# A macaron block on eight cores: value products moved from ahead of the second transpositions to between head 0's scores, the GpSimd and ScalarE weight work moved back, zero matmuls at the transpositions

## The chip, the cores and the metric

The kernel runs on all 8 NeuronCores of one Trainium2 chip (two dies of four cores). Each core works alone: there is no exchange between cores. The metric is the device time of one execution, in microseconds, and that is the time of the slowest core. PE is TensorE, DVE is VectorE, ACT is ScalarE, POOL is GpSimd, SP is the queue from which all transfers are issued.

## The reference

One macaron block over x of shape (2, 1024, 128): half a feed-forward layer, causal attention with 16 heads of 64 and rotary positions, half a feed-forward layer.

```python
x = x + 0.5 * ffn(layernorm(x))      # token shift: xr = mu_r*x + (1-mu_r)*x_prev, xk likewise
x = x + attn(layernorm(x))           # q, k with rotary positions, causal softmax, out @ wo.T + bo
x = x + 0.5 * ffn(layernorm(x))
# ffn:  sigmoid(xr @ W_r.T) * (square(relu(xk @ W_k.T)) @ W_v.T)
# attn: softmax(q k^T / 8) v, heads joined, then the output projection
```

## The kernel before

Four cores share one batch row. Every core computes the first feed-forward layer and the keys for all 1024 tokens, but queries, outputs and the last layer only for its own 264 (256 and a halo row per block). Tokens come in three groups: g = 0 is a small tile of halo rows, g = 1 and g = 2 are four tiles of 128 tokens each. The order on each engine is written out by hand, and semaphores join the engines.

**The front** (to about 36 to 42 us). `transpose_group(0, g)` (L816) turns the normalised tokens, ScalarE copies them out (`operands`, L481 to L487), then TensorE runs `project_keys` (L832, L833), `project_gates` (L841, L842) and `project_values` (L850). ScalarE does ReLU (L504) and sigmoid (L509), VectorE squares (L638) and updates the residual: L647 multiplies, L650 adds to X, L603 and L606 take the statistics. GpSimd turns variances into scales (`norm_scale`, L395 and L398), VectorE normalises (L611), and `transpose_group(1, g)` turns the result. ScalarE and VectorE split it into two parts for products at float32 precision (L526, L527, L668, L670). The weights are split likewise: ScalarE rounds them into heads (L499, four quads of 512 columns, waiting for `weights_loaded`), GpSimd subtracts for the rests (`weight_rests`, L425).

**Value products.** The value and output weights of a head are multiplied into one 128 x 128 matrix, kept in `VO`. GpSimd first subtracts the first column from all others (L415, L417, L421: `value_weights_ready` reaches 3), then TensorE forms 16 products in four quads (L872) in PSUM banks 4 and 5, and ScalarE copies each quad out (L521, `vo_ready`). The weights lie in `wvo`, a view into the second half of `parts_k`, which the rounded keys of quad 1 overwrite later.

**The first units.** `project(g, u, half)` (L902) projects queries (u = 0) and two halves of keys for quads 0 and 1. VectorE multiplies by the rotary tables (`products`, L688; it waits for the tables and for all four weight rests), GpSimd adds (`rotate`, L451), ScalarE rounds (`round_unit`, L545), GpSimd subtracts (L455). One unit, (0, 2), is added by TensorE (L1006) and subtracted by VectorE (L698) instead. SP stores queries to DRAM (`stack_queries`, L328), loads them again and stacks the keys of each head (`stack_keys`, L358, L361): head by head, in one queue.

**The heads.** `first_scores` (L916, mask L927), the maximum per query (`begin_max` on ScalarE L553, `maximum` on VectorE L712, transposed by L956, reduced by L717, turned back by `max_rows` L962, spread by L727), `second_scores` (L940), exponentials on ScalarE (L562), weighted tokens (L978) and `project_out` (L995). A head's parts take turns in five score banks. After head 15 the second feed-forward layer runs on the core's own tokens; `keep_busy(17, 4)` (L822) multiplies zeros ahead of it.

What sets the order around the change: GpSimd does the value subtraction between its first `norm_scale` calls and those of the second normalisation, ScalarE does the four weight heads between `operands` and the first ReLU, TensorE does all value products between `project_values(2)` and `transpose_group(1, 0)`.

Of the kernel before, what the change touches and what calls it, by code (L numbers as in the profile page):

```python
# [107 lines left out]
def macaron(nc, x_in, halo_in, w_in, b_in, wv_in, wo_in, bv_in, bo_in, rope_k_in, rope_q_in, wr_t, wk_t, wv_t, mu_in,  # L108
            mask_in, tiles_in, first_in, out):
    ctx = ExitStack()  # L110
    with ctx:
# [271 lines left out]
        def _(pool):  # L383
            pool.memset(ones[:, :], 1.0).then_inc(keys_ones_set, 1)
# [5 lines left out]
                               pattern=[[-1, P]], channel_multiplier=1).then_inc(identity_ready, 1)  # L390

# [9 lines left out]
            for g in range(3):  # L401
# [4 lines left out]
            pool.memset(filler[:, :].bitcast(F32), 0.0).then_inc(filler_set, 1)  # L406
# [6 lines left out]

            pool.wait_ge(value_weights_loaded, 48)
            pool.tensor_copy(wv_first[:, :], wvo[:, 0, :, 0]).then_inc(value_weights_ready, 1)  # L415
            pool.wait_ge(value_weights_ready, 1)
            pool.tensor_tensor(wvo[:, 0, :, :], wvo[:, 0, :, :],  # L417
                               wv_first[:, :].unsqueeze(2).to_broadcast([DK, H, E]),
                               ALU.subtract).then_inc(value_weights_ready, 1)
            pool.wait_ge(value_weights_ready, 2)  # L420
            pool.tensor_copy(wvo[:, 0, :, 0], bv[:, :]).then_inc(value_weights_ready, 1)  # L421
# [36 lines left out]
            for unit in FIRST_UNITS:  # L458
                if unit != QUICK_UNIT:
                    rotate(*unit)  # L460
# [15 lines left out]
        def _(act):  # L476
# [20 lines left out]
            act.wait_ge(weights_loaded, 32)  # L497
            for g in range(QUADS):
                act.activation(ws[:, 0, g, :], w_raw[:, g * 4 * P:(g + 1) * 4 * P],  # L499
                               ACT.Copy).then_inc(weight_heads_ready, 1)  # L500
# [15 lines left out]
            gates(1)  # L516
            relu_of_keys(2)
            gates(2)
            for g in range(QUADS):
                act.wait_ge(vo_summed, g + 1)  # L520
                act.activation(VO[:, QUAD * g:QUAD * (g + 1), 0:E],  # L521
                               PS[:, 4 + g % 2, :].rearrange("p (h e) -> p h e", e=E), ACT.Copy).then_inc(vo_ready, 1)
# [48 lines left out]
            for unit in FIRST_UNITS[:-2]:  # L571
                round_unit(*unit)
            begin_max(0)
            round_unit(*FIRST_UNITS[-2])
# [232 lines left out]
        def _(pe):  # L807
# [15 lines left out]

            pe.wait_ge(identity_ready, 1)
            for g in range(3):
                transpose_group(0, g)
# [48 lines left out]
            for g in range(3):  # L875
                transpose_group(1, g)
# [296 lines left out]
```

## Time and profile before

| | us |
|---|---|
| median of 3 runs | 181.19 (180.35 to 181.95) |
| the profiled execution, device time | 182.71 |
| its span, slowest core (core 2) | 180.8 |
| its spans, all cores | 173.5 to 180.8 |
| busy on core 2: PE / PE weight loads | 152.9 / 132.4 |
| busy on core 2: DVE / ACT / POOL | 117.1 / 61.9 / 66.5 |

Busy time is a sum over stages with different limits, so it doesn't say what bounds a stage. The windows view gives busy time and the granted TensorE clock by stretch (1.00 is 2.4 GHz, 0.50 is 1.2 GHz; before the first change that it records it shows 1.00). The chain of waits follows the work that ended last back to the start. The timeline lists instructions in order, with the idle time of the engine before each and what ended it.

### The profile page before, as it was taken

The numbers are of one execution on the slowest core, as the hardware profiler recorded it, in microseconds if no ns is written. First come the engines' busy times: TensorE is split into PE (matmuls) and PEld (weight loads), VectorE is DVE, ScalarE is ACT, GpSimd is POOL, SyncE is SP. The second block draws the span as 40 slices with busy tenths as digits, with TensorE's granted clock in tenths as the row PEclk, the third lists the DMA queues.
The fourth block names the chain that finished last, engine by engine and source line by source line (L and its number), as shares of the span: only waits on it lengthen the run. The fifth ranks groups of instructions, "written<-read, shape, count | busy, mean of one in ns | idle before, by whom it ended". The sixth has DMA issues, their size and how long they took to land.

```text
span 180.8 us, 3016 instructions; the slowest of 8 cores (173.5 to 180.8 us)
## 1 busy us (share of the span) xinstructions
PE 152.9 (85%) x992; PEld 132.4 (73%) x992; DVE 117.1 (65%) x344; ACT 61.9 (34%) x139; POOL 66.5 (37%) x82
## 2 busy tenths in 40 slices
PE   0079946988875578999999999999999999999891
PEld 0063735977532466998999999999999999998561
DVE  1661595818967387457897889896777666744432
ACT  3046120250341345413434613535444233334011
POOL 5330575261958526430559630828500000000100
PEclk9999996555999555569999999999999999999999
DMA  3999940000259997559988699975696920000001
GB/s 82 196 234 187 399 144 5 0 0 0 68 125 229 228 223 153 153 129 234 226 195 220 134 231 221 224 189 141 144 202 148 207 44 4 0 0 4 0 0 30
DMA packets 12852, 24.21 MB, mean 134 GB/s; under 512 B 2731, under 2 KB 8982, under 8 KB 12453
## 3 DMA queue, kind: packets, MB, share of 16 engines
q1 hardware_dynamic: 12837, 24.02, 57.6%
q8 instruction: 8, 0.13, 0.3%
q14 instruction: 7, 0.06, 0.1%
HBM read 8.93 MB, written 2.43 MB: 63 GB/s over the span
## 4 chain that ended last, share of the span: by engine, by line
PE 69%; DVE 13%; DMA 7%; SPq 3%; issue 3%; POOL 3%; ACT 1%; DVEq 0%
PE PS L978 22%; PE PS L940 8%; PE PS L916 7%; PE PS L995 6%; PE PS L902 5%; PE PS L872 4%; PE PS L956 3%; DVE X L650 3%; DMA X<-in_x 3%; DMA KS<-parts_k 3%; DVE early L712 2%; DVE rt L688 2%; PE PS L822 2%; PE PS L816 2%; PE PS L962 2%
## 5 line engine op out<-in xcount | busy, mean ns | idle before, releaser
L978 PE MATMUL PS<-early,XN 128*128 128x264 f32 (+7 forms) x256 | 47.1, 320 | 0.0
L712 DVE TENSOR_TENSOR early<-PS,early 128x231 f32<-128x231 f32 (+6 forms) x112 | 32.8, 293 | 13.0 <-PE PS L927 5.8
L978 PEld LDWEIGHTS PS<-early,XN 128*128 128x128 f32 x256 | 38.7, 196 | 2.0
L916 PE MATMUL PS<-QS,KS 128*128 128x264 f32 (+7 forms) x128 | 28.7, 330 | 3.1 <-DMA KS<-parts_k 3.1
L451 POOL TENSOR_TENSOR rt<-rt 128x512 f32<-128x512 f32 (+1 forms) x22 | 23.3, 1082 | 19.4 <-DVE rt L688 19.4
L562 ACT ACTIVATE early<-PS 128x496 f32<-128x496 f32 (+1 forms) x48 | 21.0, 502 | 15.2 <-PE PS L940 15.2
L916 PEld LDWEIGHTS PS<-QS,KS 128*128 128x128 f32 x128 | 22.3, 216 | 3.7 <-issue 3.5
L688 DVE SCALAR_TENSOR_TENSOR rt<-PS,b_all,rope_k 128x512 f32<-128x512 f32 x32 | 22.2, 743 | 1.9 <-PE PS L902 1.6
L455 POOL TENSOR_TENSOR parts_k<-rt,parts_k 128x512 f32<-128x512 f32 x14 | 17.5, 1273 | 8.8 <-ACT parts_k L545 8.8
L553 ACT ACTIVATE early<-PS 128x264 f32<-128x264 f32 x16 | 6.3, 391 | 41.1 <-PE PS L927 41.1
L940 PE MATMUL PS<-QB,KB 67*128 67x264 f32 (+7 forms) x128 | 18.8, 292 | 0.4 <-DVE QB L727 0.4
L940 PEld LDWEIGHTS PS<-QB,KB 67*128 67x128 f32 x128 | 17.3, 208 | 0.6 <-issue 0.6
L902 PE MATMUL PS<-xs,ws 128*128 128x512 f32 x48 | 15.3, 444 | 1.5 <-DVE rt L688 1.5
L995 PE MATMUL PS<-VO,Y 128*88 128x130 f32 x96 | 15.4, 284 | 0.8 <-ACT Y L569 0.5
L470 POOL TENSOR_TENSOR var_eps<-mv,eps 88x3 f32<-88x3 f32 x1 | 0.2, 190 | 42.0 <-DVE mv L788 42.0
L717 DVE TENSOR_REDUCE neg_max<-PS 88x3 f32<-88x384 f32 x16 | 8.8, 552 | 8.8 <-PE PS L956 8.8
L742 DVE SCALAR_TENSOR_TENSOR XQ<-PS,recip,XQ 88x128 f32<-88x128 f32 x48 | 13.8, 341 | 1.0 <-POOL XQ L466 0.5
L816 PE MATMUL PS<-ident,XN 128*128 128x128 f32 (+2 forms) x18 | 4.7, 414 | 9.8 <-DVE XN L611 9.6
L902 PEld LDWEIGHTS PS<-xs,ws 128*128 128x128 f32 x48 | 9.1, 211 | 3.9 <-DVE rt L688 2.6
L995 PEld LDWEIGHTS PS<-VO,Y 128*88 128x88 f32 x96 | 11.0, 158 | 1.2 <-issue 0.6
L927 PE MATMUL PS<-mask_bf,ident_bf 128*128 128x66 bf16 (+3 forms) x80 | 11.2, 208 | 0.0
L816 PEld LDWEIGHTS PS<-ident,XN 128*128 128x128 f32 (+2 forms) x18 | 3.4, 215 | 10.5 <-issue 7.9
(104 smaller groups left out, 208.0 us busy)
## 6 DMA issues: line engine op xcount, KB each, us to landing
KS<-parts_k SPq DMA_DIRECT2D x64, 128.0 KB, 3.9
KB<-parts_k SPq DMA_DIRECT2D x32, 128.0 KB, 3.7
q_scratch<-parts_q SPq DMA_DIRECT2D x16, 132.0 KB, 2.5
QS<-q_scratch SPq DMA_DIRECT2D x8, 264.0 KB, 4.0
rope_k<-in_rope_k SPq DMA_DIRECT2D x1, 2048.0 KB, 18.7
QB<-q_scratch SPq DMA_DIRECT2D x4, 264.0 KB, 4.9
rt<-in_w SPq DMA_DIRECT2D x1, 1024.0 KB, 7.8
rope_q<-in_rope_q SPq DMA_DIRECT2D x1, 528.0 KB, 13.0
```

The lines of the kernel that those rows point to most:

```text
L451: pool.tensor_tensor(place[:, 2 * half, :], place[:, 2 * half, :], place[:, 3 - 2 * half, :], ALU.add).then_inc(sums_ready, 1)
L455: pool.tensor_tensor(unit_parts(g, u, 2 + half), place[:, 2 * half, :], unit_parts(g, u, half), ALU.subtract).then_inc(part_rests_ready, 1)
L562: act.activation(PT[:, h % 2, PART_START[part]:PART_START[part] + n], PS[:, bank_of(h, part), 0:n], ACT.Exp).then_inc(exps_ready, 1)
L688: dve.scalar_tensor_tensor(out=rt[:, n % 2, 2 * half + k, cols], in0=PS[:, fill_bank(fill), cols], scalar=b_all[:, g, what:what + 1], in1= ...
L712: dve.tensor_tensor(place, PS[:, bank_of(h, part), start:start + cols_of(b)], place, ALU.max).then_inc(max_steps, 1)
L742: dve.scalar_tensor_tensor(out=XQ[:, t, :], in0=bank[:, t, 0:E], scalar=recip[:, h % 2, t:t + 1], in1=XQ[:, t, :], op0=ALU.mult, op1=ALU.a ...
L816: done = pe.transpose(PS[:, g, k * P:k * P + width], XN[rows, t, :], ident[rows, 0:width])
L902: done = pe.matmul(place, weights[:, a, :], tokens[:, b, :], start=(n == 0), stop=(n == 2))
L916: pe.matmul(bank[:, start:start + cols_of(b) + extra(b)], KS[:, slot, b * P:(b + 1) * P], QS[:, h % Q_RING, b * PITCH - extra(b):], start= ...
L940: done = pe.matmul(bank[:, start:start + cols_of(b) + extra(b)], KB[:, slot, b * P:(b + 1) * P], QB[:, h % Q_RING, b * PITCH - extra(b):], ...
L978: done = pe.matmul(PS[:, Y_BANK, b * PITCH:NQ], XN[:, b, :], PT[:, h % 2, col:col + cols_of(b)], start=(b == 0), stop=(b == PARTS[2][-1][0]))
L995: done = pe.matmul(PS[0:QT, out_bank(h), t * OUT_PITCH:(t + 1) * OUT_PITCH], Y[:, h % 2, t * QT:(t + 1) * QT], VO[:, h, :], start=True, st ...
```

## The change

Five things move, and nothing that is computed changes.

- GpSimd sets the filler first of all, and `ones` after the identity. The value subtraction moves from ahead of the second normalisation's scales to behind `rotate(0, 0)` and `rotate(0, 1)`.
- ScalarE's weight heads move from ahead of the first ReLU to behind `gates(1)` (quads 0 and 1) and `gates(2)` (quads 2 and 3).
- The value products move from ahead of `transpose_group(1, 0)` to behind the last first unit (quads 0 and 1), behind head 0's first scores (quad 2) and behind the transposition of its maximum (quad 3); they use PSUM banks 3 and 4, and TensorE waits for all four copies before head 1's first scores.
- ScalarE's copies of the value products move behind the rounding of unit (1, 0): quads 0 and 1 ahead of `begin_max(0)`, 2 and 3 behind it.
- Zero matmuls of 512 columns: eight ahead of the first transposition, five behind the halo tile's; ten, three and three behind those of the second round.

```diff
--- before.py
+++ after.py
@@ -381,13 +381,14 @@
 
         @block.gpsimd
         def _(pool):
-            pool.memset(ones[:, :], 1.0).then_inc(keys_ones_set, 1)
+            pool.memset(filler[:, :].bitcast(F32), 0.0).then_inc(filler_set, 1)
             pool.memset(ident[:, :], 0.0).then_inc(constants_set, 1)
             pool.memset(neg_half[:, :], -0.5).then_inc(constants_set, 1)
             pool.memset(eps[:, :], EPS).then_inc(constants_set, 1)
             pool.wait_ge(constants_set, 3)
             pool.affine_select(out=ident[:, :], in_=ident[:, :], compare_op=ALU.not_equal, fill=1.0, base=0,
                                pattern=[[-1, P]], channel_multiplier=1).then_inc(identity_ready, 1)
+            pool.memset(ones[:, :], 1.0).then_inc(keys_ones_set, 1)
 
             def norm_scale(n, g, tiles, rows):
                 cols = slice(tiles[0], tiles[-1] + 1)
@@ -403,22 +404,12 @@
 
 
             pool.wait_ge(normalized, 3)
-            pool.memset(filler[:, :].bitcast(F32), 0.0).then_inc(filler_set, 1)
             pool.memset(XT3[:, 0:1], 0.0).then_inc(before_first_set, 1)
             pool.memset(VO[:, :, E:E + 2], 0.0).then_inc(constants_set, 1)
             pool.wait_ge(constants_set, 4)
             pool.memset(VO[0:1, :, E:E + 1], 1.0).then_inc(aux_set, 1)
 
 
-
-            pool.wait_ge(value_weights_loaded, 48)
-            pool.tensor_copy(wv_first[:, :], wvo[:, 0, :, 0]).then_inc(value_weights_ready, 1)
-            pool.wait_ge(value_weights_ready, 1)
-            pool.tensor_tensor(wvo[:, 0, :, :], wvo[:, 0, :, :],
-                               wv_first[:, :].unsqueeze(2).to_broadcast([DK, H, E]),
-                               ALU.subtract).then_inc(value_weights_ready, 1)
-            pool.wait_ge(value_weights_ready, 2)
-            pool.tensor_copy(wvo[:, 0, :, 0], bv[:, :]).then_inc(value_weights_ready, 1)
 
             def weight_rests(g):
                 pool.wait_ge(weight_heads_ready, g + 1)
@@ -455,9 +446,18 @@
                     pool.tensor_tensor(unit_parts(g, u, 2 + half), place[:, 2 * half, :],
                                        unit_parts(g, u, half), ALU.subtract).then_inc(part_rests_ready, 1)
 
-            for unit in FIRST_UNITS:
-                if unit != QUICK_UNIT:
-                    rotate(*unit)
+            rotate(0, 0)
+            rotate(0, 1)
+            pool.wait_ge(value_weights_loaded, 48)
+            pool.tensor_copy(wv_first[:, :], wvo[:, 0, :, 0]).then_inc(value_weights_ready, 1)
+            pool.wait_ge(value_weights_ready, 1)
+            pool.tensor_tensor(wvo[:, 0, :, :], wvo[:, 0, :, :],
+                               wv_first[:, :].unsqueeze(2).to_broadcast([DK, H, E]),
+                               ALU.subtract).then_inc(value_weights_ready, 1)
+            pool.wait_ge(value_weights_ready, 2)
+            pool.tensor_copy(wvo[:, 0, :, 0], bv[:, :]).then_inc(value_weights_ready, 1)
+            for unit in FIRST_UNITS[3:]:
+                rotate(*unit)
             for h in range(H):
                 if h - 1 in UNIT_AT:
                     rotate(*UNIT_AT[h - 1])
@@ -494,10 +494,6 @@
 
             for g in range(3):
                 operands(g)
-            act.wait_ge(weights_loaded, 32)
-            for g in range(QUADS):
-                act.activation(ws[:, 0, g, :], w_raw[:, g * 4 * P:(g + 1) * 4 * P],
-                               ACT.Copy).then_inc(weight_heads_ready, 1)
             def relu_of_keys(g):
                 act.wait_ge(keys_ready, g + 1)
                 n = BLOCKS if g == 0 else CHUNK
@@ -514,12 +510,15 @@
             relu_of_keys(1)
             gates(0)
             gates(1)
+            act.wait_ge(weights_loaded, 32)
+            for g in range(2):
+                act.activation(ws[:, 0, g, :], w_raw[:, g * 4 * P:(g + 1) * 4 * P],
+                               ACT.Copy).then_inc(weight_heads_ready, 1)
             relu_of_keys(2)
             gates(2)
-            for g in range(QUADS):
-                act.wait_ge(vo_summed, g + 1)
-                act.activation(VO[:, QUAD * g:QUAD * (g + 1), 0:E],
-                               PS[:, 4 + g % 2, :].rearrange("p (h e) -> p h e", e=E), ACT.Copy).then_inc(vo_ready, 1)
+            for g in range(2, QUADS):
+                act.activation(ws[:, 0, g, :], w_raw[:, g * 4 * P:(g + 1) * 4 * P],
+                               ACT.Copy).then_inc(weight_heads_ready, 1)
             for g in range(3):
                 n = BLOCKS if g == 0 else CHUNK
                 act.wait_ge(transposed, 3 + g + 1)
@@ -570,7 +569,16 @@
 
             for unit in FIRST_UNITS[:-2]:
                 round_unit(*unit)
+            def copy_value_products(g):
+                act.wait_ge(vo_summed, g + 1)
+                act.activation(VO[:, QUAD * g:QUAD * (g + 1), 0:E],
+                               PS[:, 3 + g % 2, :].rearrange("p (h e) -> p h e", e=E), ACT.Copy).then_inc(vo_ready, 1)
+
+            copy_value_products(0)
+            copy_value_products(1)
             begin_max(0)
+            copy_value_products(2)
+            copy_value_products(3)
             round_unit(*FIRST_UNITS[-2])
             begin_max(1)
             for h in range(H):
@@ -821,9 +829,13 @@
                 for _ in range(count):
                     pe.matmul(PS[:, bank, :], filler[:, 0:P], filler[:, :], start=True, stop=True)
 
+            pe.wait_ge(filler_set, 1)
+            keep_busy(8, 7)
             pe.wait_ge(identity_ready, 1)
-            for g in range(3):
-                transpose_group(0, g)
+            transpose_group(0, 0)
+            keep_busy(5, 7)
+            transpose_group(0, 1)
+            transpose_group(0, 2)
 
             def project_keys(g):
                 cols = GROUP_COLS[g]
@@ -863,17 +875,23 @@
             project_values(2)
 
 
-            pe.wait_ge(value_weights_ready, 3)
-            for g in range(QUADS):
+            transpose_group(1, 0)
+            keep_busy(10, 4)
+            transpose_group(1, 1)
+            keep_busy(3, 4)
+            transpose_group(1, 2)
+            keep_busy(3, 4)
+
+            def value_products(g):
+                if g == 0:
+                    pe.wait_ge(value_weights_ready, 3)
                 if g >= 2:
                     pe.wait_ge(vo_ready, g - 1)
                 for k in range(QUAD):
                     h = QUAD * g + k
-                    done = pe.matmul(PS[:, 4 + g % 2, k * E:(k + 1) * E], wvo[:, 0, h, :], wvo[:, 1, h, :],
+                    done = pe.matmul(PS[:, 3 + g % 2, k * E:(k + 1) * E], wvo[:, 0, h, :], wvo[:, 1, h, :],
                                      start=True, stop=True)
                 done.then_inc(vo_summed, 1)
-            for g in range(3):
-                transpose_group(1, g)
 
             def project(g, u, half, h=0):
                 fill = 2 * unit_no(g, u) + half
@@ -1013,12 +1031,16 @@
                     if unit == (1, UNIT_Q) and half == 1:
                         sum_quickly()
                     project(*unit, half)
+            value_products(0)
+            value_products(1)
             pe.wait_ge(mask_ready, 2)
             pe.wait_ge(quick_rests_ready, 2)
-            pe.wait_ge(vo_ready, QUADS)
             for part in range(3):
                 first_scores(0, part)
+            value_products(2)
             transpose_max(0)
+            value_products(3)
+            pe.wait_ge(vo_ready, QUADS)
             first_scores(1, 0)
             max_rows(0)
             first_scores(1, 1)
@@ -1053,7 +1075,6 @@
             project_out(H - 2)
             weigh_tokens(H - 1, (1, 2))
             project_out(H - 1)
-            pe.wait_ge(filler_set, 1)
             keep_busy(17, 4)
 
 
```

## Rows read from the trace of the kernel before

**Rows 1.** Spans of the cores: us, mean granted TensorE clock.

```profile
core 2: 180.8 us, clock 0.896
...
core 7: 175.5 us, clock 0.912
```

**Rows 2.** Windows of core 2: busy us of each engine, granted clock, DMA share, GB/s.

```profile
60.00:70.00 10.00, 7.96 (x41) 7.35 (x41) 7.38 (x20) 4.58 (x8) 3.08 (x4) 0.50 1.04 223
...
100.00:160.00 60.00, 59.77 (x500) 57.30 (x498) 46.87 (x145) 24.19 (x59) 15.43 (x15) 1.00 0.64 142
```

**Rows 3.** Chain that ended last, core 2: start us, us, what.

```profile
20.59 3.30 DVE X L650
...
25.03 2.05 DVE X L650
...
30.96 7.12 PE PS L872 x32
...
169.04 3.67 PE PS L822 x17
```

**Rows 4.** Chain that ended last, core 5, GpSimd's value subtraction.

```profile
22.42 4.15 POOL parts_k L417
```

**Rows 5.** Timeline of core 2, TensorE: start, us, line, shapes, count [idle before, releaser].

```profile
9.91 2.38 PE L816 MATMUL PS<-ident,XN 128*128 128x128 f32 x8 [1.94 <-DVE XN L611]
...
12.90 2.05 PE L832 MATMUL PS<-early,ffn_w 128*128 128x512 f32 x2
...
19.86 1.47 PE L850 MATMUL PS<-ffn_w,early 128*8 128x128 f32 x10
21.17 1.02 PE L832 MATMUL PS<-early,ffn_w 128*128 128x512 f32 x2
...
22.89 0.38 PE L841 MATMUL PS<-ffn_w,early 128*128 128x128 f32 x2
```

**Rows 6.** Timeline of core 5, from the value products to the first rotary product.

```profile
26.88 3.89 PE L872 MATMUL PS<-parts_k 64*128 64x128 f32 x32 [0.81 <-POOL parts_k L421]
...
28.82 0.67 DVE L647 SCALAR_TENSOR_TENSOR XN<-PS,XN 128x512 f32<-128x512 f32 x1
...
29.53 0.69 DVE L650 TENSOR_TENSOR X<-X,XN 128x512 f32<-128x512 f32 x1
...
32.46 0.66 PE L816 MATMUL PS<-ident,XN 128*128 128x128 f32 x4 [1.53 <-DVE XN L611]
...
37.09 1.29 DVE L688 SCALAR_TENSOR_TENSOR rt<-PS,b_all,rope_q 128x264 f32<-128x264 f32 x3 [0.66 <-PE PS L902]
```

**Rows 7.** Timelines: first rotary product of cores 2 and 7, core 7's first projection.

```profile
42.62 1.69 DVE L688 SCALAR_TENSOR_TENSOR rt<-PS,b_all,rope_q 128x264 f32<-128x264 f32 x4 [0.65 <-PE PS L902]
...
36.45 1.69 DVE L688 SCALAR_TENSOR_TENSOR rt<-PS,b_all,rope_q 128x264 f32<-128x264 f32 x4 [0.65 <-PE PS L902]
...
12.25 2.05 PE L832 MATMUL PS<-early,ffn_w 128*128 128x512 f32 x2
```

**Rows 8.** Timeline of core 2 from 50 to 70 us, GpSimd and TensorE.

```profile
49.73 2.50 POOL L455 TENSOR_TENSOR parts_k<-rt,parts_k 128x512 f32<-128x512 f32 x2
...
56.16 0.96 PE L902 MATMUL PS<-xs,ws 128*128 128x512 f32 x3 [0.36 <-DVE rt L688]
60.21 0.75 PE L916 MATMUL PS<-QS,KS 128*128 128x264 f32 x2 [3.09 <-DMA KS<-parts_k]
...
64.07 0.87 PE L956 MATMUL PS<-ident,early 128*88 128x128 f32 x3 [1.42 <-DVE early L712]
...
65.85 0.31 PE L962 MATMUL PS<-ident,neg_max 88*3 88x88 f32 x1 [0.41 <-DVE neg_max L717]
```

**Rows 9.** Timeline of core 0, first scores of head 4.

```profile
80.84 0.50 PE L916 MATMUL PS<-QS,KS 128*128 128x264 f32 x2 [0.31 <-DMA KS<-parts_k]
```

**Rows 10.** ScalarE's weight heads on core 5 (timeline); a window of core 2.

```profile
16.96 2.19 ACT L499 ACTIVATE ws<-rt 128x512 fp32r<-128x512 f32 x4 [4.64 <-DMA b_all<-in_b]
...
26.00:27.00 1.00, 0.00 (x0) 0.00 (x0) 1.00 (x1) 0.00 (x0) 0.52 (x1) 1.00 0.04 4
```

## Prediction

> **What bounds the kernel now.** I read the spans of all cores first: core 7 has 175.5 us, core 2 has 180.8 and is the slowest [rows 1], and the slowest is the metric. The profiled execution took 182.71 us as a whole, so 1.9 us lie around its span; the three runs shown have a median of 181.19, 1.5 us below this execution.
>
> Second, the windows. From 100 to 160 us TensorE is busy 59.77 of 60 us at the full granted clock [rows 2]: the head loop is bound by TensorE, and the change touches nothing in it. Between 60 and 70 us the clock is 0.50 while TensorE is 80% busy. In the first 20 us durations tell the clock: two 512-column products take 2.05 us at 12.90 and 1.02 at 21.17 [rows 5]. TensorE starts at the lower of its two levels, 1.2 GHz, and reaches 2.4 GHz between the two.
>
> Third, the moment when VectorE starts the first rotary product (L688, rope_q): 42.62 on core 2, 36.45 on core 7 [rows 7]. Span minus this moment is 138.2 and 139.1. From here to the end the cores need nearly the same time; what differs is the front. A microsecond saved before L688 is a microsecond of span, unless something behind it is not tied to it.
>
> Fourth, the front itself, from the chain that ended last on core 2 [rows 3]: VectorE's residual addition L650, 3.30 us for an 8-row tile and 2.05 for the next, then 32 value products, 7.12 us. Ahead of these stand the projections at the low clock [rows 5].
>
> **The change, part by part.**
>
> *Zero matmuls at the start.* The filler is set first on GpSimd, so eight products run on a TensorE that is idle before, and five more behind the halo tile's transposition. No row shows one there; the nearest, the last stage's fillers, are 17 in 3.67 us, 0.216 each [rows 3], so an estimated 0.43 at half clock: 3.4 us for eight, 2.1 for five. Core 2's gap ahead of the x transpositions is 1.94 us [rows 5], so at half clock the five cost 0.2, at full nothing. What they may give: the clock is up when the projections begin. By rows at full clock the TensorE chain then is four 512-column products 1.72 (21.17 to 22.89), gates of the halo and of the first group 0.44 + 1.78 (4 and 16 products, 0.11 each, as in the 0.22 that a pair behind 22.89 takes), values of both 1.47, keys of the last group 1.72, its gates 1.78, its values 1.1 (eight of the ten of the 1.47) [rows 5]: 10.0 us. It starts where L832 starts, 12.90 on core 2 and 12.25 on core 7 [rows 5, 7], less 0.4 for faster transpositions: the last values end at 22.5 and 21.85. If the clock stays low until it rises now, keys and gates take 6.96 (12.90 to 19.86) instead of 3.94: 3.0 us more. That is the other bound; I take the full clock, since thirteen dense products are added where TensorE idled.
>
> *GpSimd's value subtraction behind two rotations.* It takes 4.15 us on core 5 [rows 4], where the next scale is queued behind it; on core 2 it holds L650: 3.30 us for 8 rows, where 128 rows take 0.69 on core 5 [rows 3, 6]. In the front nothing waits for it any more. At its new place it follows the rests of keys half 1, which end at 52.23 on core 2 (49.73 + 2.50), and ends near 56.4; the value products come at 57.1 (56.16 + 0.96) [rows 8]. Its cost there is nothing; the cover is the wait for the first keys, up to 60.21, and past that each microsecond would be paid. Behind it on GpSimd the rotations of quad 1 come some 1.5 us later; their stores to DRAM stand on SP behind four heads of key transfers anyway.
>
> *ScalarE's weight heads behind the gates.* 2.19 us of copies, which begin at 16.96 on core 5 when the biases land [rows 10], no longer stand ahead of the first ReLU. Two of the four (1.1 us) now stand ahead of the last group's ReLU: 16.96 + 1.1 + 0.6 = 18.7 on core 5, while that group's gates keep TensorE until about 20 to 21. Hidden, with some 2 us of cover; these copies are the next thing to be late.
>
> *Value products out of the front.* They are 7.12 us on core 2 and 3.89 at full clock on core 5, where part of them lay under the normalisation [rows 3, 6]. The second transpositions now wait for VectorE alone. Ten, three and three zero products fill their waits: 2.2 us of fillers in a wait of 3.6 (28.82 to 32.46 on core 5) [rows 6]. At half clock they overrun it by 0.7.
>
> *From the last values to L688.* Core 5 has little stall here: 28.82 to 37.09, 8.3 us [rows 6], for residual, statistics, scale, normalisation, transpositions, splitting and the first projection. That gives L688 at 30.8 on core 2 (saves 11.8: span 169.0) and 30.15 on core 7 (saves 6.3: span 169.2). The tables are there by then: the transfers are at 0.04 of the DMA engines at 26 us on core 2 [rows 10]. Both cores meet near 169.1.
>
> *Value products among the scores.* A quad is a fourth of 3.89 or of 7.12: 0.97 or 1.78 us [rows 3, 6]. Quads 0 and 1 (1.9) lie in the 3.09 us in which TensorE waits for keys. Quad 2 lies in the 1.42 us ahead of the maximum's transposition at 64.07 [rows 8]. Quad 3, ScalarE's copy of 0.60 and head 1's first scores (0.75 at half clock) then stand ahead of the row maxima, which come at 65.85 now: at full clock 64.07 + 0.44 + 0.97 + 0.60 + 0.5 = 66.6, +0.7; at half 64.07 + 0.87 + 1.78 + 0.60 + 0.75 = 68.1, +2.2. Queued behind TensorE's wait for the copies are the scores of heads 0 and 1; queued behind the copies on ScalarE are the rounding of keys (1,1), the begin of head 1's maximum and the exponentials. Against that, TensorE no longer idles for 3 us ahead of 60, so the clock may stay up there and the first heads run faster. That can't run ahead far: on core 0, head 4's scores wait for keys that SP issues in a chain tied to L688, and TensorE waited only 0.3 us for them [rows 9]. So this part lies between -0.7 (that wait and a little more) and +2.5 (the cold price and a late exponential table); I take +0.5, nearer to the full clock because the idle time ahead of the fall is filled.
>
> Sum: 169.1 + 0.5 + 1.9 = **171.5 us**, 11.2 below this execution's 182.71 and 9.7 below the median.
>
> **Rivals.**
> 1. *The early clock stays low.* 3.0 us more: 174.5. For it: TensorE was busy from 9.91 on and the clock was still low at 12.90 [rows 5]. Against: dense products now start some 8 us earlier. 0.18.
> 2. *The insert among the scores costs its cold price.* The clock falls near 60 us all the same: 171.5 + 2 = 173.5. For it: 10 us at 80% busy did not lift the clock [rows 2]. Against: what preceded the fall was a wait of 3.09 us, which is filled. 0.22.
> 3. *Another subtraction holds the residual addition.* The later quad weights (L425) still run on GpSimd between the scales. Core 2's second L650 took 2.05 for 0.69 [rows 3, 6], which is 1.4 more, with the value subtraction over by then: 172.9. Against: on core 5 none was held. 0.10. The Trainium skill, "SBUF — State Buffer", Practical consequences, states that a VectorE instruction with two SBUF inputs and a GpSimd instruction that reads SBUF exclude each other; core 2's rows agree with it.
> 4. *The front's gain isn't carried*, since a transfer not tied to L688 sets the scores: 176 to 181 if half or more is lost. The idle DMA engines at 26 us speak against it. 0.05.
> 5. *The biases come late* (slower than before). ScalarE now waits for them between two ReLUs, and GpSimd's first weight rest stands ahead of the scale of the first group. From their landing to L688 it is about 1.1 + 0.6 + 0.7 + 1.1 + 8.3 = 11.8 us; they decide the front from a landing at 19 us on, and the kernel is slower than before from 31 on (11.8 ahead of 42.62). They land at 16.96 on core 5. 0.03.
>
> **The numbers.** My forecast has 0.42. The range of 168.5 to 176.0 reaches up over rivals 1, 2 and 3, alone or two together, and down to a front 2.5 us better with the scores' insert at its lower bound. About 1% is what a measurement here can tell from no change. Faster by over 1% takes my case, rivals 1 to 3 and most of 4: 0.94; within 1% 0.03; slower 0.03.
>
> **What the profile would show.** L832 on 512 columns at the pair price of 1.02 from the start; L650 under 0.75 on every core; no L872 ahead of the second transpositions; L688 near 30 on all cores; span minus L688 at 138 to 140; a granted clock of 1.00 from 57 to 75. The forecast is wrong if L688 comes later than 33, or if head 1's scores come over 2 us later against L688 than before.

## The result and the profile after

The changed kernel takes **175.29 us** (median of 4 runs, 174.93 to 176.18) beside 181.49 (180.35 to 181.95) for the kernel before on the same chip: ratio 0.966, 95% interval 0.957 to 0.975. It is faster, and the time lies inside the forecast range, but 3.8 us above the figure of 171.5. Of the 9.7 us that were forecast 6.2 came (181.49 − 175.29); a good third is missing. Times here are medians of all runs, while the ratios, the mean spans and the time of experiment 5 leave out slow runs, in which one die shows a lower clock and takes longer (there, one of 193.79 us).

The profiled execution took 174.93 us. The spans of all cores (us, mean granted clock), which answer to [rows 1]:

```profile
core 0: 170.2 us, clock 0.949
core 1: 170.7 us, clock 0.950
core 2: 169.7 us, clock 0.950
core 3: 171.7 us, clock 0.930
core 4: 172.9 us, clock 0.951
core 5: 172.5 us, clock 0.926
core 6: 171.0 us, clock 0.940
core 7: 173.1 us, clock 0.951
```

Cores 0 and 2 are at 170, close to the 169.6 of the forecast (169.1 + 0.5). The metric is the slowest core, and that one is 3 us longer. In the changed kernel the keys are L844 and L845 (L832 and L833 before), the residual addition is L658 (L650), a weight rest L416 (L425), the first rotary product L696 (L688), the value products L892 and their copy L574, the scores L934, the maximum's transposition and rows L974 and L980, a zero product L830. Timelines of the front, first core 0, then core 7 (they answer to [rows 5] to [rows 7]; lines between those shown are left out, here and below):

```profile
11.04 1.10 PE L844 MATMUL PS<-early,ffn_w 128*128 128x512 f32 x2
17.69 1.97 DVE L658 TENSOR_TENSOR X<-X,XN 128x512 f32<-128x512 f32 x1
30.56 1.69 DVE L696 SCALAR_TENSOR_TENSOR rt<-PS,b_all,rope_q 128x264 f32<-128x264 f32 x4 [0.26 <-PE PS L920]
...
12.17 2.06 PE L844 MATMUL PS<-early,ffn_w 128*128 128x512 f32 x2
14.02 1.91 PE L845 MATMUL PS<-early,ffn_w 128*128 128x512 f32 x2
20.83 1.97 DVE L658 TENSOR_TENSOR X<-X,XN 128x512 f32<-128x512 f32 x1
20.99 1.25 POOL L416 TENSOR_TENSOR ws<-rt,ws 128x512 fp32r<-128x512 f32 x1
33.69 1.69 DVE L696 SCALAR_TENSOR_TENSOR rt<-PS,b_all,rope_q 128x264 f32<-128x264 f32 x4 [0.25 <-PE PS L920]
```

Two things are to be seen. Core 0 has the first key products at 2.4 GHz (1.10 a pair), core 7 at 1.2 GHz (2.06): cores 0, 1, 2 and 5 are like the one (they have the early clock), 3, 4, 6 and 7 like the other. And L658 takes 1.97 us on both, as on all eight cores, instead of 0.69 [rows 6], with GpSimd's weight rest of 1.25 us beside it.

The windows of core 7 (columns as in [rows 2]) and its timeline show what became of the clock among the first scores, with the line of core 7 before that corresponds to 58.06 last:

```profile
50.00:55.00 5.00, 3.10 (x26) 2.64 (x24) 2.62 (x8) 1.59 (x3) 2.62 (x3) 0.89 1.04 226
55.00:60.00 5.00, 4.31 (x20) 3.62 (x19) 2.05 (x5) 2.57 (x5) 1.40 (x2) 0.50 1.03 234
60.00:65.00 5.00, 4.19 (x21) 3.53 (x21) 3.77 (x10) 2.97 (x6) 3.59 (x4) 0.50 0.46 117
65.00:70.00 5.00, 5.00 (x22) 4.68 (x22) 2.30 (x6) 2.11 (x4) 2.48 (x3) 0.50 0.54 137
70.00:75.00 5.00, 4.76 (x40) 4.50 (x39) 3.65 (x11) 1.07 (x3) 1.44 (x2) 0.90 1.09 228
```

```profile
48.10 2.05 PE L892 MATMUL PS<-parts_k 64*128 64x128 f32 x16
50.97 0.47 PE L934 MATMUL PS<-QS,KS 128*128 128x264 f32 x2 [0.82 <-DMA KS<-parts_k]
55.30 2.07 PE L892 MATMUL PS<-parts_k 64*128 64x128 f32 x8
58.06 0.78 PE L934 MATMUL PS<-QS,KS 128*128 128x264 f32 x2 [0.69 <-ACT VO L574]
58.74 0.34 PE L980 MATMUL PS<-ident,neg_max 88*3 88x88 f32 x1
...
58.73 0.76 PE L916 MATMUL PS<-QS,KS 128*128 128x264 f32 x2
```

The first two quads fill the wait for the keys as planned: 0.82 us of it is left, where it was 3.09 [rows 8]. The clock falls at about 54 us all the same, quad 3 costs 2.07 us for eight products, and the row maxima come 25.05 us behind L696 (58.74 − 33.69), where core 2 had 23.23 before (65.85 − 42.62, [rows 7, 8]) and core 7 23.53 (59.98 − 36.45).

### The profile page after: what moved, and what is told of

It is laid out like the page before. It is cut to its first block, busy times and chain, and to the rows that moved or that the text cites. A ratio compares the mean times of both kernels' runs of the same rounds, so it can differ in the third digit from the quotient of the medians.

```text
span 173.1 us, 3074 instructions; the slowest of 8 cores (169.7 to 173.1 us)
## 1 busy us (share of the span) xinstructions
PE 155.0 (90%) x1021; PEld 127.6 (74%) x1021; DVE 113.9 (66%) x344; ACT 61.6 (36%) x139; POOL 66.2 (38%) x82
## 4 chain that ended last, share of the span: by engine, by line
PE 68%; DVE 12%; DMA 7%; POOL 5%; SPq 3%; issue 3%; ACT 1%; DVEq 0%; POOLq 0%
PE PS L996 22%; PE PS L958 8%; PE PS L934 8%; PE PS L1013 7%; PE PS L920 5%; PE PS L974 4%; DMA KS<-parts_k 3%; DMA X<-in_x 2%; DVE early L720 2%; PE PS L830 2%; POOL rstd L399 2%; DVE X L658 2%; PE PS L945 2%; DVE bn L611 2%; PE PS L862 1%
## 5 line engine op out<-in xcount | busy, mean ns | idle before, releaser
L996 PE MATMUL PS<-early,XN 128*128 128x264 f32 (+7 forms) x256 | 46.4, 316 | 0.0
L996 PEld LDWEIGHTS PS<-early,XN 128*128 128x128 f32 x256 | 38.0, 193 | 2.0
L934 PE MATMUL PS<-QS,KS 128*128 128x264 f32 (+7 forms) x128 | 27.6, 321 | 1.5 <-DMA KS<-parts_k 0.8
L696 DVE SCALAR_TENSOR_TENSOR rt<-PS,b_all,rope_k 128x512 f32<-128x512 f32 x32 | 22.2, 743 | 1.9 <-PE PS L920 1.6
L934 PEld LDWEIGHTS PS<-QS,KS 128*128 128x128 f32 x128 | 21.3, 208 | 2.2 <-ACT VO L574 1.0
L958 PEld LDWEIGHTS PS<-QB,KB 67*128 67x128 f32 x128 | 17.3, 208 | 0.6 <-issue 0.6
L920 PE MATMUL PS<-xs,ws 128*128 128x512 f32 x48 | 14.7, 421 | 1.9 <-DVE rt L696 1.9
L830 PE MATMUL PS<-filler 128*128 128x512 bf16 x48 | 14.3, 447 | 1.1 <-POOL filler L384 1.1
L920 PEld LDWEIGHTS PS<-xs,ws 128*128 128x128 f32 x48 | 7.8, 189 | 4.9 <-DVE rt L696 4.2
L446 POOL TENSOR_TENSOR parts_q<-rt,parts_q 128x264 f32<-128x264 f32 x8 | 5.8, 744 | 12.5 <-ACT parts_q L544 12.5
```

The costliest lines, as they stand in the source:

```text
L446: pool.tensor_tensor(unit_parts(g, u, 2 + half), place[:, 2 * half, :], unit_parts(g, u, half), ALU.subtract).then_inc(part_rests_ready, 1)
L696: dve.scalar_tensor_tensor(out=rt[:, n % 2, 2 * half + k, cols], in0=PS[:, fill_bank(fill), cols], scalar=b_all[:, g, what:what + 1], in1= ...
L830: pe.matmul(PS[:, bank, :], filler[:, 0:P], filler[:, :], start=True, stop=True)
L920: done = pe.matmul(place, weights[:, a, :], tokens[:, b, :], start=(n == 0), stop=(n == 2))
L934: pe.matmul(bank[:, start:start + cols_of(b) + extra(b)], KS[:, slot, b * P:(b + 1) * P], QS[:, h % Q_RING, b * PITCH - extra(b):], start= ...
L958: done = pe.matmul(bank[:, start:start + cols_of(b) + extra(b)], KB[:, slot, b * P:(b + 1) * P], QB[:, h % Q_RING, b * PITCH - extra(b):], ...
```

## The experiments

Where a difference is near 1 us, the mean span over the eight cores tells it better than the time, which hangs on the slowest core; both are given. The changed kernel has a mean span of 171.4 to 171.5. The ratios are to the kernel before, run on the same chip; it took 181.3 to 181.95 us in these rounds, so half a microsecond between two experiments' times says nothing. L696 and what is counted from it are read from one profiled execution of each kernel. The low stretch is the time for which the granted clock is at 0.50 among the first scores.

**1. Without the start's zero products.**

```diff
-            keep_busy(8, 7)
-            keep_busy(5, 7)
```

> The changed kernel without the eight and the five zero matmuls at the start. In the changed kernel four cores (0, 1, 2, 5) ran the first 512-column key products in 1.10 and 1.02 us a pair, four (3, 4, 6, 7) in 2.0 to 2.06, and the first rotary product came at 30.6 to 31.0 on the former and at 31.8 to 33.8 on the latter. Theory A: the zero matmuls lift the clock on some cores only, and the slowest core, which is one of the others, sets the time. Then here all eight cores show about 2.05, cores that had the fast pair lose 2 to 3 us, and the time grows only by 0.5 to 1.5 us, to about 176 to 177. Theory B: the zero matmuls bring the result most of the 3.0 us that the prediction gave them: 178 or more.

176.39 us, ratio 0.972 (0.968 to 0.977); mean span 173.0 to 173.5. All eight cores now show 2.05 a pair at the first keys, and L696 starts at 32.75 to 33.41, where it was 30.55 to 33.79. So the start fillers do lift the clock, but on half of the cores; the time sees about 1.1 us of it, the mean core 1.8 (1.2 up to L696, the rest behind it).

**2. Fourteen instead of eight at the start.**

```diff
-            keep_busy(8, 7)
+            keep_busy(14, 7)
```

> The changed kernel with fourteen zero matmuls instead of eight ahead of the first transposition, so that TensorE has no gap up to about 6.6 us. Theory A: with the gap filled the clock is up on all eight cores when the key products begin, pairs take 1.0 to 1.1 us everywhere, the first rotary product comes at about 30.6 to 31.5 on all cores, and the slowest core gains 1.5 to 3 us: 172.5 to 174. Theory B: the clock rises but falls again between the fillers and the key products on some cores, as on cores 3 and 6 of the changed kernel (it fell at 7.5 and 10.5 us there): some cores still show 2 us and the time stays within 1 us of 175.3.

174.82 us, ratio 0.964 (0.959 to 0.968); mean span 170.7 to 171.6, no certain gain. The timeline of core 3 says why:

```profile
6.25 1.25 PE L830 MATMUL PS<-filler 128*128 128x512 bf16 x5
8.32 0.66 PE L824 MATMUL PS<-ident,XN 128*128 128x128 f32 x4 [0.82 <-DVE XN L619]
9.58 0.66 PE L824 MATMUL PS<-ident,XN 128*128 128x128 f32 x4 [0.61 <-DVE XN L619]
...
10.84 1.75 PE L844 MATMUL PS<-early,ffn_w 128*128 128x512 f32 x2
```

The five zero products behind the halo's transposition take 1.25 us (2.31 on core 7 of the changed kernel): the clock is up at 6.25, now on all eight cores. Then TensorE waits 0.82 and 0.61 us for VectorE, and the first keys run at 1.75. Four of eight cores (2, 3, 4 and 6) fall back in this way; on the other four the keys run at 1.10 behind the same two transpositions.

**3. The first weight rest behind the scale of the first group** (`weight_rests(0)` and the `norm_scale` after it change places).

> The changed kernel with GpSimd's first weight rest behind the scale of the first token group instead of ahead of it. In the changed kernel the residual addition on 128 rows takes 1.97 us on all eight cores beside a weight rest of 1.25 us, and 0.69 us without one. Theory A: the rest holds the addition, and the front pays 1.3 us for it on every core: here the first such addition takes about 0.7 us, the first rotary product comes 1.0 to 1.3 us earlier, and the time is about 174.2. Theory B: what follows the addition waits for something else (gates of the last group on TensorE, about 23.5 us): the addition shortens, the last values come no earlier, and the time stays at 175.3.

175.22 us, ratio 0.963 (0.956 to 0.969); mean span 170.7 to 171.2. Timeline of core 7:

```profile
20.11 0.69 DVE L658 TENSOR_TENSOR X<-X,XN 128x512 f32<-128x512 f32 x1
...
23.32 3.03 POOL L416 TENSOR_TENSOR ws<-rt,ws 128x512 fp32r<-128x512 f32 x2
```

The first addition of 128 rows is back at 0.69 on every core, so the weight rest had held it (on core 3 the second one takes 1.83 now). L696 comes 1.1 us earlier in the mean (30.74 for 31.82), but span minus L696 grew from 139.65 to 140.09, and the low stretch lasts 20 us on six cores, where in the changed kernel it was 17 on seven: of 1.1 us the mean span keeps about 0.5, and the slowest core nothing that can be measured.

**4. The value work back in the front** (subtraction, products and copies; the rest of the change kept).

> The changed kernel with the value work put back: GpSimd's value subtraction ahead of the second scales, all value products and their copies ahead of the second transpositions. The zero matmuls and ScalarE's late weight heads stay. Theory A: the value work out of the front is the greatest part of the gain (4 to 6 of the 6 us): 179 to 181, with the first rotary product 5 to 7 us later on the slowest cores and the stage from there to the end 1 to 1.5 us shorter. Theory B: the clock and the weight heads brought most of it: 176 to 177.5.

183.52 us, ratio 1.012 (1.005 to 1.018): no gain is left, and the time is rather 1% above that of the kernel before; mean span 174.1 to 178.0. Cores of this kernel differ by 11 us. Timelines of core 1 (span 181.0, the first three lines) and core 6 (170.0, the last one); the products are L884 here, a zero product L829:

```profile
20.23 3.29 DVE L657 TENSOR_TENSOR X<-X,XN 128x512 f32<-128x512 f32 x1
...
27.34 7.19 PE L884 MATMUL PS<-parts_k 64*128 64x128 f32 x32
34.67 4.45 PE L829 MATMUL PS<-filler 128*128 128x512 bf16 x10
...
22.58 3.89 PE L884 MATMUL PS<-parts_k 64*128 64x128 f32 x32 [1.58 <-POOL parts_k L421]
```

Core 1 pays the addition held by the subtraction (3.29), products and fillers at the low clock (7.19 and 4.45); core 6 meets none of the three. Moving the value work is so worth some 8 us of the time and 4.6 of the mean span, and it is worth more to the time because it takes the dear case away from the slowest cores. Part of the dear case are the ten zero products, which were kept here and cost 4.45 us on core 1 where they took 2.33 at full clock (core 7 of the changed kernel). Behind L696 this kernel needs 138.0 us in the mean, 1.6 less than the changed one.

**5. GpSimd's subtraction alone back in the front.**

> The changed kernel with GpSimd's value subtraction alone back ahead of the second scales; the products stay among the scores. Theory A: the subtraction (4.15 us) on GpSimd is what held the residual addition and the second scales, so most of the 8 us that the value work gave comes from moving it off GpSimd's front: rope_q 2 to 4 us later, time 177.5 to 179.5. Theory B: TensorE's 7.12 us of products ahead of the second transpositions were the gain, the subtraction alone hides under keys and gates: rope_q at most 1 us later, time 175.3 to 176.3.

178.10 us (177.56 to 180.04), ratio 0.986 (0.975 to 0.996); mean span 174.7 to 175.8; L696 at 33.0 to 36.1. On cores 3 and 4 it holds the addition (3.73 and 3.60 us); on the others it stands ahead of the scales, as on core 0:

```profile
20.97 3.60 POOL L417 TENSOR_TENSOR parts_k<-parts_k,wv_first 64x2048 f32<-64x2048 f32 x1
...
25.63 1.27 DVE L620 TENSOR_SCALAR XN<-X,mv,rstd 8x128 f32<-8x128 f32 x1 [5.84 <-POOL rstd L399]
```

VectorE's normalisation waits 5.84 us for a scale that is queued behind it. L696 is 2.8 us later in the mean (34.58 for 31.82), and it and the time lie in theory A's ranges. That most of the 8 us are the subtraction's holds for the mean span only, where it costs 3.7 of the 4.6 us; of the time it is 2.8 (178.10 − 175.29), and what is left of the 8 comes with the products.

**6. ScalarE's four weight heads back ahead of the first ReLU.**

> The changed kernel with ScalarE's four weight heads (2.19 us) back ahead of the first ReLU. Theory A: once the clock is up early the first key products end at 13.0 us on such cores, before the biases have landed (the heads began at 14.12 on core 0 of the kernel before), so the heads would now hold ReLU, square and values: the front gets 1 to 3 us longer, rope_q 32 to 35, time 176.3 to 178. Theory B: the copies hide under keys and gates as they did before, and only GpSimd's rests start sooner: rope_q within 0.4, time 175.0 to 175.7.

176.66 us, ratio 0.972 (0.968 to 0.976); mean span 172.2 to 173.0. Timeline of core 7 (the addition is L655):

```profile
12.65 1.02 PE L842 MATMUL PS<-early,ffn_w 128*128 128x512 f32 x2
...
15.84 2.19 ACT L499 ACTIVATE ws<-rt 128x512 fp32r<-128x512 f32 x4 [3.46 <-DMA b_all<-in_b]
17.94 0.64 ACT L504 ACTIVATE early<-PS 128x8 f32<-128x8 f32 x2
...
21.19 1.25 POOL L416 TENSOR_TENSOR ws<-rt,ws 128x512 fp32r<-128x512 f32 x1
...
21.28 1.71 DVE L655 TENSOR_TENSOR X<-X,XN 128x512 f32<-128x512 f32 x1
```

The keys are done at 13.7, and ReLU waits until 17.94 for a transfer and the copies that wait for it. This comes only with the early clock; a core that is still at 1.2 GHz (core 2, L696 at 32.43) loses nothing by it, and neither does core 5, which has the early clock and copies from 12.30 on. The addition is held here too, 1.71 to 1.97 us on all cores.

**7. Without the zero products at the second transpositions** (`keep_busy` 10, 3 and 3 removed).

> The changed kernel without the ten, three and three zero products at the second transpositions. Theory A: they keep TensorE at 2.4 GHz through the waits for VectorE (1.5 us and more each); without them the granted clock falls ahead of the first projections on most cores, rope_q comes 0.5 to 1.5 us later and the time is 175.8 to 176.8. Theory B: these waits are too short to lower the clock, and the fall at 47 to 54 us is not theirs: rope_q within 0.3 us, time 175.0 to 175.6, or a little below where the fillers overran their waits on cores with a low clock.

176.46 us, ratio 0.974 (0.969 to 0.980); mean span 172.6 to 173.3. The granted clock falls at 24 to 28.5 us on all cores and is back at 34 to 39, as it did in the kernel before (down at 26 to 35 us, back at 38 to 46); L696 comes 1.0 us later in the mean, and span minus L696 is 140.5, with a low stretch of 20 us on all eight cores. So theory A holds, and part of its loss lies behind L696.

**8. Eleven more zero products among the first scores.**

```diff
             value_products(1)
+            pe.wait_ge(products_ready, 2 * (FIRST_FILLS - 2))
+            keep_busy(4, 6)
...
             value_products(2)
+            keep_busy(4, 6)
             transpose_max(0)
             value_products(3)
+            pe.wait_ge(products_ready, 2 * (FIRST_FILLS - 1))
+            keep_busy(3, 7)
```

> The changed kernel with eleven more zero products: four in the wait for the first keys, four behind quad 2 and three behind quad 3. Theory A: the granted clock falls at 47 to 54 us because TensorE waits in pieces there; filled, it stays 1.00 up to 75, span minus rope_q falls from 139.4 to 137.5 to 138.5 and the time to 173.8 to 174.6. Theory B: the fall is not tied to these waits, the zero products run at 0.43 each and push head 0's maximum back: span minus rope_q 139.5 to 141, time 175.3 to 176.5.

173.99 us, ratio 0.958 (0.955 to 0.962); mean span 170.1 to 170.9. The windows of core 7:

```profile
50.00:55.00 5.00, 4.89 (x32) 3.15 (x32) 3.44 (x9) 1.90 (x4) 0.36 (x2) 1.00 1.05 230
55.00:60.00 5.00, 3.21 (x24) 2.52 (x23) 3.71 (x10) 3.61 (x8) 3.73 (x4) 0.86 0.84 186
...
65.00:70.00 5.00, 5.00 (x28) 4.76 (x28) 2.27 (x8) 0.39 (x1) 1.45 (x2) 0.61 0.84 180
```

The fall is put off to 57 to 62 us and the low stretch cut from 17 (or 24, core 5) to 7 to 10 us. Span minus L696 is 138.6 in the mean instead of 139.65. The time is theory A's, the clock is not: it isn't held to 75. The waits did lower it; the next fall follows the next stretch in which TensorE waits (3.21 of 5 us busy).

**9. All four quads ahead of head 0's scores** (on ScalarE the copies of quads 2 and 3 go ahead of `begin_max(0)` too).

```diff
-            value_products(0)
-            value_products(1)
+            for g in range(QUADS):
+                value_products(g)
...
-            value_products(2)
             transpose_max(0)
-            value_products(3)
```

> The changed kernel with all four quads of value products, and their copies, ahead of head 0's first scores. Theory A: quad 3 and its copy stand between the maximum's transposition and the row maxima and cost their cold price there (about 2 us at half clock); ahead of the scores they lie in the wait for the first keys: span minus rope_q falls by 0.5 to 1.5, time 174.0 to 174.9. Theory B: the later heads wait for keys that are issued in a chain tied to rope_q, or the quads now overrun the wait for keys by what they gave: span minus rope_q within 0.4 of 139.3, time 175.0 to 175.8.

174.03 us, ratio 0.958 (0.951 to 0.964); mean span 169.7 to 170.5, span minus L696 138.6. The row maxima come 23.58 us behind L696 on core 7 (55.98 − 32.40), against 25.05. Thirty-two products take 3.89 us where the wait for keys was 3 us, and that is cheaper than quads 2 and 3 in the chain of the scores, where they took 1.16 and 2.07 us on core 7.

**10. All four quads ahead, and the waits behind them filled,** with eight zero products ahead of the maximum's transposition and three ahead of the row maxima.

> All four quads of value products ahead of head 0's first scores, and zero products in the two waits that are left behind them: eight ahead of the maximum's transposition (a wait of 2.2 us), three ahead of the row maxima (1.0 us). Theory A: what is lost among the scores has two separate causes, the place of quads 2 and 3 and the clock's fall; both removed, span minus rope_q is 137.6 to 138.2 and the time 173.0 to 173.7. Theory B: they are one and the same 0.9 us (quads moved, the fall costs nothing more; or the fall filled, the quads' place costs nothing more): span minus rope_q 138.4 to 138.8, time 173.8 to 174.3.

173.83 us, ratio 0.958 (0.952 to 0.964); mean span 170.3 to 170.4, span minus L696 138.35. The two edits repair the same microsecond, nearly all of it: theory B.

**11. The same, with experiments 2 and 3.**

> The same, with fourteen instead of eight zero products at the start and GpSimd's first weight rest behind the scale of the first group. Theory A: the front's 1.2 us from the weight rest and what the start fillers add are carried to the end now that the clock among the scores holds: rope_q 29.0 to 31.5, span minus rope_q within 0.3 of that of the kernel without these two edits, time 172.0 to 172.8. Theory B: what the front gains is given back behind rope_q, as when the rest was moved alone (139.0 to 140.7 instead of 139.4): time 173.2 to 174.0.

172.52 us, ratio 0.948 (0.939 to 0.958); mean span 168.2 to 168.7. L696 is 2.15 us earlier in the mean (29.76), span minus L696 0.4 longer: with the scores' part repaired most of the front's gain is carried. Seven cores have the early clock; core 7 has not, and is the slowest (170.6).

**12. The same, with the last start waits filled.**

```diff
-            keep_busy(5, 7)
+            keep_busy(9, 7)
             transpose_group(0, 1)
+            keep_busy(3, 7)
             transpose_group(0, 2)
```

> The same as the one before, with nine instead of five zero products behind the halo's transposition and three between the x transpositions, so that TensorE's waits of 0.82 and 0.61 us there are filled (0.22 each at full clock). Theory A: these two waits let the granted clock fall ahead of the first keys on about half of the cores; filled, all eight cores run the first 512-column key products at 1.02 to 1.10 a pair, the cores' spans lie within 2 us of each other and the time is 171.0 to 172.0. Theory B: the fall has another cause, half of the cores still show 2.05, or the fillers delay the transpositions: time within 0.4 of the kernel with five.

**170.75 us** (170.26 to 172.95), ratio 0.940 (0.933 to 0.947); mean span 167.7 to 167.9, the cores between 166.4 and 169.0. Timeline of core 7 (keys L845, L846):

```profile
7.02 2.12 PE L830 MATMUL PS<-filler 128*128 128x512 bf16 x9
9.10 0.65 PE L824 MATMUL PS<-ident,XN 128*128 128x128 f32 x4
9.59 0.81 PE L830 MATMUL PS<-filler 128*128 128x512 bf16 x3
10.36 0.66 PE L824 MATMUL PS<-ident,XN 128*128 128x128 f32 x4
...
11.62 1.10 PE L845 MATMUL PS<-early,ffn_w 128*128 128x512 f32 x2
...
18.27 0.69 DVE L658 TENSOR_TENSOR X<-X,XN 128x512 f32<-128x512 f32 x1
...
29.86 1.69 DVE L696 SCALAR_TENSOR_TENSOR rt<-PS,b_all,rope_q 128x264 f32<-128x264 f32 x4 [0.26 <-PE PS L921]
```

No wait is left between the halo's transposition and the keys, and all eight cores run the first keys at 1.10 and 1.02. It is a little better than theory A's 171.0, and this version beats both kernels.

## Why the prediction was right in direction and 3.8 us off in size

**What held.** The value work was the bulk, and moving it gives some 8 us with the zero products in place (experiments 4 and 5). Its subtraction holds no product up at the new place: on core 7 it ends at 47.1, and the products start at 48.10 with no wait for it. Quads 0 and 1 lie in the wait for the first keys. The weight heads hide behind the gates. Of the other rivals, late biases and a front whose gain is not carried at all were not seen.

**What failed: "I take the full clock".** The working put 18.3 us between the first 512-column keys and L688 (12.50 to 30.8). Experiment 12, with the clock up and no addition held, shows 18.24 on core 7 (29.86 − 11.62) and on core 0 (30.08 − 11.84): the chain itself was sized rightly. The clock's part was not. Half of the cores ran the keys at 1.2 GHz, and core 7 needed 21.52 us (33.69 − 12.17), core 0 19.52. The clock costs 2.0 us of that, less than the 3.0 that rival 1 was given, but rival 1 had to hold on one core of eight only to set the time. Its chance was weighed as if there were one core. The forecast's own limit, L688 not later than 33, was passed on cores 4 and 7.

**What failed: "L650 under 0.75 on every core".** Rival 3 came true, with its row on core 2 [rows 3] put aside for one on core 5. It cost 1.28 us (1.97 − 0.69) on each core. The price of 1.4 was near it, the chance of 0.10 too low. Experiment 3 shows that the weight rest holds the addition. What put the two side by side is the part of the change that the prediction counted as pure gain: the value subtraction left GpSimd's queue, and the rest behind it moved up. On core 7 before, GpSimd came to the rest (L425) only behind the subtraction, long after the addition, which began at 21.03 and took 0.69; now it comes to it at 20.99:

```profile
21.86 3.60 POOL L417 TENSOR_TENSOR parts_k<-parts_k,wv_first 64x2048 f32<-64x2048 f32 x1
...
26.45 1.26 POOL L425 TENSOR_TENSOR ws<-rt,ws 128x512 fp32r<-128x512 f32 x1
```

The new place of the weight heads is not the reason. With the heads back in front the addition is still held on all cores (experiment 6), and with the subtraction back in front it takes 0.69 on the six cores where the subtraction itself doesn't hold it (experiment 5). The Trainium skill, "SBUF — State Buffer", section "Who interferes with whom", has the rule that a VectorE instruction with two SBUF inputs and a GpSimd instruction that reads SBUF contend; the 1.97 and 0.69 us agree with it.

**Core 7 by the terms.** Its L688 was forecast at 30.15 and came at 33.69, 3.54 later: 0.32 by a later start (12.17 for 11.85), 1.28 by the held addition, 2.0 by the clock, less 0.06 for the shorter chain. Behind L696 it needed 139.4, where 139.05 plus the 0.5 taken for the insert gives 139.55. The span was so 3.4 above the 169.7 that the working gives for this core, and that is the miss. The agreement behind L696 is in part luck, as the next paragraph shows.

**What failed among the scores: "a granted clock of 1.00 from 57 to 75", and the term of +0.5.** The idle time ahead of the old fall was filled, and the clock fell all the same, at 47.5 to 54 us: 19.7 to 20.2 us behind L696 on seven cores and 17.3 on core 5, where before it was 16.3 to 18.2 us behind L688. Rival 2 held: the insert cost about its cold price. On core 7 head 1's first scores came 24.37 us behind L696 (58.06 − 33.69), 2.1 more than on core 7 before (58.73 − 36.45 = 22.28), and past the forecast's own limit of 2. At the end of core 7's span no more than 0.4 us of this is left, but its low stretch was 20 us before and is 17 now, so these two don't compare. Cores with a low stretch of 17 us needed 137.6 to 137.8 us behind L688 before (0, 5 and 6) and need 139.1 to 139.7 behind L696 in the changed kernel; in experiment 4, with the value work in front, such cores need 137.4 to 137.5. In the mean of these cores (137.7, 137.4 and 139.3) the value work among the scores so cost 1.6 to 1.9 us and not 0.5. Experiments 8 to 10 win about 1.0 to 1.3 us of it back (span minus L696 of 138.6 and 138.35 for 139.65), and either edit gives most of that.

The length of the low stretch goes with a price of its own. In the changed kernel and in experiments 1 to 3 and 5 to 7, which have the same order among the scores, cores with 17 us of it need 139.0 to 140.0 us from L696 to the end, cores with 20 us 139.9 to 141.6, and the two with 24 us 141.9 to 142.0. This is likely where part of experiment 3's gain in the front went, since six of its cores have the longer stretch; no run changes that length alone.

**What stays open.** What lengthens the low stretch from 17 to 20 us on some cores is not shown. How much of the late loss is the clock, and how much the place of quads 2 and 3, stays open too, since experiments 8 and 9 both move the fall and shorten the low stretch. Nor was it settled why the clock stayed up on seven cores in experiment 11 and on four in experiment 2, with the same start.

## What to carry to other kernels

Where the metric is the slowest of several cores, give a rival the chance that it holds on any of them: an edit that helps "most cores" gives the time little until it helps the last. Let zero matmuls that lift the clock reach without a hole to the work that is to profit: with two waits of under a microsecond left open, four cores had lost the clock by the keys in experiment 2 and one in experiment 11, and with both filled none had in experiment 12. And when work is moved off one engine's queue, look what moves up beside its neighbours: here it was a small subtraction that met a two-input addition on all cores.

## What the runs showed of the hardware that was not expected

- The same start had the clock at 2.4 GHz by the first keys on four of eight cores and not on the others. On two of the others (cores 3 and 6) it had been up, with the five zero products in 1.25 us, and had fallen by 7.8 and 10.7 us. In experiment 2 it was up on all eight and was lost on four, behind waits of 0.82 and 0.61 us ahead of short transpositions.
- Once down among the scores, the clock stayed at 0.50 for 17 us on seven cores of the changed kernel and for 24 on core 5, although TensorE was busy 4.19 to 5.00 of each 5 us on core 7 from 55 to 70.
- VectorE's addition shows its start 0.16 us before GpSimd's subtraction (20.83 and 20.99) and still takes the subtraction's length more.
